# An identity matmul into the turn's bank, and one 128x512 copy for two of three rows

## The diff under test

The turn's bank first receives the whole 128x512 query stack of the group, through a matmul with the identity. The four matmuls that turn the maxima add to it instead of starting anew. One copy takes the whole bank back into the stack, in place of two copies of three rows each, on ScalarE for groups 0 to 6 and on VectorE for group 7. The count of the bank's readers follows.

```diff
 def reads(kind, n):
-    if kind == "turn":
-        return 2 * (n + 1)
-    if kind in ("ffn", "comb"):
+    if kind in ("ffn", "comb", "turn"):
         return n + 1
...
             def keep_rows(g):
                 act.wait_ge(rows_ready, g + 1)
-                bank = pb(pieces(("turn", g))[0][0])
-                for t in range(2):
-                    act.activation(q_stack[t * SH:t * SH + MR, g // 2, g % 2, :, :].rearrange("m a s -> m (a s)"),
-                                   bank[t * SH:t * SH + MR, :], ACT.Copy).then_inc(rows_kept, 1)
+                act.activation(q_stack[:, g // 2, g % 2, :, :].rearrange("m a s -> m (a s)"),
+                               pb(pieces(("turn", g))[0][0]), ACT.Copy).then_inc(rows_kept, 1)
...
             def keep_rows(g):
                 dve.wait_ge(rows_ready, g + 1)
-                bank = pb(pieces(("turn", g))[0][0])
-                for t in range(2):
-                    nc.vector.tensor_copy(q_stack[t * SH:t * SH + MR, g // 2, g % 2, :, :].rearrange("m a s -> m (a s)"),
-                                          bank[t * SH:t * SH + MR, :]).then_inc(rows_kept, 1)
+                nc.vector.tensor_copy(q_stack[:, g // 2, g % 2, :, :].rearrange("m a s -> m (a s)"),
+                                      pb(pieces(("turn", g))[0][0])).then_inc(rows_kept, 1)
...
                 free_bank(pe, ("turn", g))
+                nc.tensor.matmul(pb(PLACE["turn", g] % RING), ident_bf[:, :],
+                                 q_stack[:, g // 2, g % 2, :, :].rearrange("m a s -> m (a s)"), start=True, stop=False)
                 for r in range(ROWS // 2):
                     last = nc.tensor.matmul(pb(PLACE["turn", g] % RING)[:, r * P:(r + 1) * P],
                                             neg_parts[:, g % 2, r, :, :].rearrange("p t m -> p (t m)"), ident_bf[:, :],
-                                            start=True, stop=True)
+                                            start=False, stop=(r == ROWS // 2 - 1))
```

## The program it belongs to

```python
xn = _layernorm(x, axis=-1)
Q, K = rope(Q), rope(repeat(K))
scores = jnp.einsum('bqhd,bkhd->bhqk', Q, K) / math.sqrt(D)
probs = jax.nn.softmax(scores, axis=-1)        # subtracts each query's maximum
out = jnp.einsum('bhqk,bkhd->bqhd', probs, V).reshape(b, s, H * D)
x = x + out @ Wo.T + ffn(xn)
```

## The kernel as it stood

| | |
|---|---|
| time, median of 3 runs | 147.17 us (146.82 to 147.36) |
| profiled execution, its own time | 146.16 us |
| profiled execution, span of the slowest core | 144.1 us |
| spans of the 8 cores | 142.4 to 144.1 us |
| granted TensorE clock of the cores, mean | 0.975 to 1.0 |
| busy TensorE, VectorE, ScalarE, GpSimd | 126.4, 105.8, 96.0, 66.4 us |

### One profiled run, no edit

One profiled execution on the slowest core, in us unless ns is written; L12 is line 12 of the kernel. 1 busy time (PEld: TensorE's weight loads), 2 busy tenths in 40 slices (PEclk: granted clock), 3 DMA queues, 4 the chain that ended last, 5 costly groups with the idle time before them and its releaser, 6 DMA issues.

```text
span 144.0 us, 2926 instructions; the slowest of 8 cores (142.4 to 144.1 us)
## 1 busy us (share of the span) xinstructions
PE 126.4 (88%) x1134; PEld 59.8 (42%) x1134; DVE 105.8 (73%) x157; ACT 96.0 (67%) x145; POOL 66.4 (46%) x105
## 2 busy tenths in 40 slices
PE   5807979868969799899999999999899899999992
PEld 2305949637647235225222222222223223224991
DVE  5088829854996895796889989989899795452562
ACT  4025381679335786985988988988988989995000
POOL 8100000899419928936972953903996902000000
PEclk9995599999999999999999999999999999999999
DMA  3999924740289940010001001000400010011102
GB/s 82 241 379 324 324 98 154 255 93 18 36 286 191 240 201 5 0 39 0 5 0 36 0 5 36 0 11 30 73 22 19 0 36 2 5 58 38 38 17 73
DMA packets 9741, 12.49 MB, mean 87 GB/s; under 512 B 1136, under 2 KB 7040, under 8 KB 9472
## 3 DMA queue, kind: packets, MB, share of 16 engines
q1 hardware_dynamic: 9296, 11.84, 27.8%
q10 hardware_dynamic: 432, 0.47, 1.1%
HBM read 9.41 MB, written 2.89 MB: 85 GB/s over the span
## 4 chain that ended last, share of the span: by engine, by line
PE 61%; ACT 17%; issue 8%; DVE 6%; DMA 5%; ACTq 1%; POOL 1%
PE psum L955 18%; ACT probs L587 10%; PE psum L904 9%; PE psum L928 9%; PE psum L940 7%; PE psum L978 5%; DMA res<-x 5%; DVE unit_max L733 3%; PE psum L832 3%; ACT q_stack L579 3%; PE psum L861 3%; PE psum L807 3%; ACT xnT L499 2%; PE psum L819 1%; PE psum L851 1%
## 5 line engine op out<-in xcount | busy, mean ns | idle before, releaser
L733 DVE TENSOR_REDUCE unit_max<-psum 128x2 f32<-128x1024 f32 (+1 forms) x75 | 76.3, 1062 | 13.8 <-PE psum L904 13.3
L587 ACT ACTIVATE probs<-psum 128x1024 f32<-128x1024 f32 (+1 forms) x73 | 64.2, 922 | 7.2 <-PE psum L928 6.4
L955 PE MATMUL psum<-probs,v_aug 128*32 128x256 f32 x512 | 40.7, 391 | 0.5 <-ACT probs L587 0.3
L904 PE MATMUL psum<-k_stack,q_stack 51*128 51x512 bf16 x128 | 29.4, 381 | 4.1 <-ACT probs L587 3.5
L928 PE MATMUL psum<-q_stack,k_stack 51*128 51x512 bf16 x128 | 25.2, 386 | 0.2
L955 PEld LDWEIGHTS psum<-probs,v_aug 128*32 128x32 f32 x512 | 10.1, 108 | 18.2 <-issue 14.2
L928 PEld LDWEIGHTS psum<-q_stack,k_stack 51*128 51x128 bf16 x128 | 6.3, 92 | 25.5 <-issue 14.4
L425 POOL CAST neg_parts<-neg_max 128x8 bf16<-128x8 f32 x8 | 1.7, 218 | 29.2 <-DVE neg_max L740 29.2
L904 PEld LDWEIGHTS psum<-k_stack,q_stack 51*128 51x128 bf16 x128 | 8.7, 94 | 15.3 <-ACT probs L587 11.8
L553 ACT ACTIVATE gate<-psum 128x256 f32<-128x256 f32 x10 | 3.8, 382 | 11.1 <-PE psum L940 8.8
L940 PE MATMUL psum<-x_high,w_gu_high 128*128 128x256 f32 x32 | 9.8, 306 | 1.4 <-issue 1.2
(11 more groups left out here) (100 smaller groups left out, 152.5 us busy)
## 6 DMA issues: line engine op xcount, KB each, us to landing
gu<-wgu SPq DMA_DIRECT2D x10, 256.0 KB, 8.7
w_dn<-wdn SPq DMA_DIRECT2D x1, 1280.0 KB, 8.3
res<-x SPq DMA_DIRECT2D x4, 256.0 KB, 7.7
xn<-weights_by_expert SPq DMA_DIRECT2D x1, 1024.0 KB, 7.0
heads_out<-heads SPq DMA_DIRECT2D x8, 128.0 KB, 1.7
q_stack<-q_stacks SPq DMA_DIRECT2D x6, 96.0 KB, 4.3
k_stack<-k_stacks SPq DMA_DIRECT2D x12, 48.0 KB, 3.8
spread_all<-spread SPq DMA_DIRECT2D x1, 384.5 KB, 8.5
```

What stands on the lines that cost most here:

```text
L587: act.activation(probs[:, i % PSLOTS, part * BLK:(part + n) * BLK], psum[:, bank:bank + n, :].rearrange("p b n -> p (b n)"), ACT.Exp, scal ...
L733: nc.vector.tensor_reduce(unit_max[:, g % 2, a * OT + qt, part:part + n, kh], psum[:, bank:bank + n, :], AX.X, ALU.max).then_inc(max_done, 1)
L904: last = nc.tensor.matmul(pb((PLACE["max", m] + e) % RING), q_stack[rows, p, t, a, qt * P:(qt + 1) * P], k_stack[rows, p, kh * BLK:(kh + 1 ...
L955: last = nc.tensor.matmul(pb(COLLECT)[h * VW:(h + 1) * VW, 0:OWN], v_aug[:, v // 2 * 2 + e, kt, :], probs[:, i % PSLOTS, h * OWN:(h + 1) * ...
```

## Measured

Run time went down by 1.6%.

| | before | after |
|---|---|---|
| time, median of 6 runs each | 147.43 us | 144.99 us |
| ratio after / before, 95% interval | | 0.984 (0.981 to 0.987) |
| profiled execution, its own time | 146.16 us | 144.96 us |
| spans of the 8 cores | 142.4 to 144.1 us | 141.6 to 142.9 us |

The kernel became 1.6% faster, about 2.3 us by the ratio. The forecast was 0.6 us faster, 146.6 us, in a range from 145.3 to 147.5 us. Some executions of a kernel take 1.5% or more longer than its fastest, as one of the six before did (150.09 us), and the ratios, the intervals and the medians of the experiments leave such executions out.

The account below looks back on a forecast made before the run. The prediction took a chain of waits almost wholly through TensorE, left only at turns for ScalarE, to bound the kernel. Six turns gain 1.0 us, first and last cost 0.4 us: 147.17 becomes 146.6 us, range 145.3 to 147.5 us.

Parts of the forecast that it names:

- ScalarE's copies held TensorE up at each turn: At each turn, TensorE waits for the bank of ScalarE's exponential after two three-row copies; removing one releases it 0.58 us earlier.
- a copy of 128 partitions costs what one of three costs: ScalarE's copy at a turn: 512 elements in a row take 588 ns with three partitions, 599 ns with 128.
- the identity matmul takes 0.21 us of TensorE: At each turn, one added bf16 matmul of 512 columns occupies TensorE for about 0.21 us.
- the first and the last turn only pay: Turn 0, with TensorE gapless, and the last, copied by VectorE, each pay 0.2 us, 0.4 us together.
- the other way round could happen: Late matmul's wait belongs to VectorE's reductions, eight 0.21 us matmuls lengthen TensorE's chain: 148.9 us; slower by over 0.5%, chance 0.15.
- the term per turn: At six turns inside the loop, TensorE's 0.37 us idle less 0.21 us added work gives 0.16 us each, 1.0 us.
- Its best case: If banks ScalarE freed late held TensorE elsewhere, up to the full idle time of six turns, 2.2 us, could return.

## Afterwards

### Why the prediction was wrong in size and right in direction

The main cause of the gain: one copy of about 0.58 us left ScalarE's queue at each turn, and that queue was the later of the two paths to the exponential whose PSUM bank TensorE waits for (ScalarE's queue, and TensorE's own issue of the scores). With one small copy taken away and nothing else put in its place, the distance between the starts of two successive turns fell by 0.58 us, and the kernel took 144.12 us where the kernel before took 147.26 us. The identity matmul takes 0.22 us of that back, since with it and one copy less TensorE's own path to the same exponential has become the later one: the distance fell from 10.56 to 10.19 us, by 0.37 us, and a second identity matmul raised it by 0.22 us again. These are the turns between 80 and 111 us.

Point by point:

- That ScalarE's copies held TensorE up at each turn was right. The exponential behind the copies began 2.23 us after the turn's first matmul before the change and 1.87 us after it now.
- That a copy of 128 partitions costs what one of three costs was right: 0.59 to 0.63 us against 0.57 to 0.59 us.
- That the identity matmul takes 0.21 us of TensorE was right: 0.22 us.
- That the first and the last turn only pay was right. On core 4, from turn 0 to the matmul that ends the start of the loop it took 50.28 - 43.46 = 6.82 us before and 50.62 - 43.57 = 7.05 us now, 0.23 us more. TensorE does not work there without a gap, as the prediction had it: it waits 0.53 and 0.31 us for ScalarE, in both kernels alike. On core 1, from the last turn to the start of VectorE's last addition it took 141.14 - 121.27 = 19.87 us before and 139.83 - 119.83 = 20.00 us now, 0.13 us more.
- That the other way round could happen, the wait belonging to VectorE's reductions, was wrong: removing a copy of ScalarE's alone moved the turns by 0.58 us, with VectorE's reductions between them unchanged.
- The step that failed is the term per turn: "ScalarE would release it 0.58 us earlier, but the engine, 0.21 us later with its own work, closes only 0.37 - 0.21 = 0.16 us". That term, 0.16 us, was too small: the turns between 80 and 111 us gave 0.37 us each, and turns 1 and 2, with a feed-forward tile before them, 0.53 and 0.52 us.

The term took TensorE's idle time for all that could be won, and then took the added work off it. Its best case rests on the same cap, as it gave back no more than the full idle time, 6 x 0.37 = 2.2 us; less the 0.4 us of the first and the last turn that is 145.4 us, near the end of the range that the measured 144.99 us missed. That the net gain of a turn, 0.37 us, equals the idle time of 0.37 us is chance. It is the difference of two path lengths, 2.23 - 1.87 us, and with the copy gone and no identity matmul a turn gave 0.58 us.

The maxima are computed as a pair of 51-row matmuls in the two halves of the array, and in an undelayed pair the two run at the same time: 0.38 us busy for both. Before the change the first of the pair went at 92.65 us and the second at 93.39 us. Of those 0.74 us only 0.37 us show as idle; the other 0.37 us count as busy, for a matmul that would have cost nothing beside its partner. The Trainium skill, "TensorE: Matmul & The Clock Gate", section "The mechanism", says that matmuls on different row groups start a few nanoseconds apart and overlap; the trace agrees, 0.38 us for two matmuls that take 0.37 to 0.39 us each.

The books close with that. From the turn at 90 us to the next TensorE was idle 0.37 us before the change, and not at all after it. It got 0.22 us of new work, so by idle time alone the gain is 0.15 us. The delayed pair counted 0.37 + 0.39 = 0.76 us busy before and 0.57 us after, 0.19 us less. Together that is 0.34 us of the 0.37 us measured. The Trainium skill, "Perfetto Trace Analysis", section "Identifying the Most-Contended Engine", warns that the busy share of matmuls is not a good measure of how close TensorE is to its limit, because pipelined matmuls look smaller in the trace. The warning holds here, but the busy time erred the other way: it was too large, as 9.63 busy us in 10 left 0.37 us, and a turn could give back 0.58 us.

The sound sum needs no idle time. It compares two paths from one common start, the turn's first matmul. ScalarE's path was 2.23 us and becomes 2.23 - 0.58 = 1.65 us. TensorE's path was at 1.65 us and becomes 1.65 + 0.22 = 1.87 us; the trace before could have given it, as the scores of that exponential were issued at 91.30 us, 1.22 us after the turn, and an exponential that waits for its scores begins 0.43 us after they are issued (87.79 - 87.36 in the kernel before, 91.68 - 91.25 in the kernel after). The later path is 1.87 us, and the gain 0.36 us per turn. At turns 1 and 2 TensorE's path was 1.50 + 0.43 = 1.93 us and stays so, as a wait there takes up the identity matmul, and ScalarE's was 2.45 us, which gives 0.52 us. Six turns with four at 0.37 and two at 0.5 us, less 0.2 us at the start and 0.1 to 0.2 us at the end, make about 2.1 us; measured were 2.3 us with an interval of 1.9 to 2.7 us.

### What to carry to other kernels

When a change relieves one engine and loads another, follow both paths from a common start to the instruction that waits, and take the later one before and after; do not subtract the added work from the visible idle time. Where matmuls run in pairs on separate rows of the array, a late partner costs the pair its overlap, which the profile shows as busy. A matmul on a path that is the earlier of two is free, and the same matmul is paid in full once the other path has been shortened by more than its slack: here 0 us and 0.22 us per turn.

### What the runs showed of the hardware

A matmul that streams 512 bf16 columns through all 128 rows cost as much as a pair of 51-row ones, 0.22 us from its start to the next. Adding the first matmul to the same bank with the four that turn the maxima brought no wait that the trace shows: L911 took 0.39 us after an L908, and L915 0.40 us alone.

The cores of one run do not lose their clock at the same place. In the kernel after, core 1 took 57.59 - 42.86 = 14.73 us from turn 0 to turn 1 and core 4 13.39 us; between 50 and 57 us the granted clock was 0.76 on core 1 and 1.00 on core 4. The first is the mean of a stretch that was in part at the upper level, 2.4 GHz (1.00), and in part at the lower, 1.2 GHz; it fell after 50.5 us, when TensorE had shortly before waited 0.53 and 0.31 us for ScalarE. Core 4 waited as long at the same place and kept its clock. Core 4 had 0.72 between 30 and 36 us, after TensorE had stood still for 0.64 and 1.19 us, where core 1 had 1.00. That is why the turns were compared beyond 60 us, or on one core with the same clock in both traces.
